# Where a four-layer spatial kernel scales its pointless columns: moved from the coherent scan to the point rows and the selection

## The diff under test

The streaming leaves coherent_scan. The columns 64 to 159 (EARLY = 6 pieces of PIECE = 16 columns for each half of the rows, 12 an image) are streamed in point_rows, with DVE in POOL's part. The columns 160 to 255, 12 pieces an image again, are streamed in select_points by POOL, between the fetch of the next image's rows and the wait for this image's indices. A piece is now half as large (0.5 MB, operations of 128x1024), and the two stages stream 96 each. In both, SP issues the loads and stores of the pieces; in the selection that is all that SP still does in its loop, and cx, mn, mb and mx are issued by ACT where it has made them. nrm is kept once in place of twice, so that ACT waits for the last image's transposes and for the store of mn before it writes there.

```diff
@@ point_rows, sync @@
-                for b in range(B):
+                def points(b):
                     if b >= 2:
                         sp.wait_ge(s_t, (b - 1) * (NT // 2))
                     sp.dma_start(x[:, b % 2, :, :],
                                  x3[b, :, 0:NPTS // C, :].rearrange("(r p) w c -> p r (w c)", p=P)).then_inc(s_x[b % 2], 16)
+
+                def store(n):
+                    sp.wait_ge(s_out, n + 1)
+                    sp.dma_start(piece(out, n), xt[:, n % 4, :]).then_inc(s_xs[n % 4], 16)
+
+                for b in range(min(B, 2)):
+                    points(b)
+                for b in range(B):
+                    for n in range(b * NPC, (b + 1) * NPC):
+                        if n >= 4:
+                            sp.wait_ge(s_xs[n % 4], 16 * (n // 4))
+                        sp.dma_start(xt[:, n % 4, :], piece(x3, n)).then_inc(s_xt[n % 4], 16)
+                        if n >= 2:
+                            store(n - 2)
+                    if b + 2 < B:
+                        points(b + 2)
...
@@ point_rows, vector @@
+                    nc.vector.tensor_scalar(s1[:, :, :], rb, 1.0, None, ALU.add)
+                    nc.vector.tensor_tensor(s0[:, :, :], rb, mb_, ALU.mult).then_inc(s_sc, 1)
+                    dve.wait_ge(s_sc, b + 1)
+                    for n in range(b * NPC, (b + 1) * NPC):
+                        dve.wait_ge(s_xt[n % 4], 16 * (n // 4 + 1))
+                        v = xt[:, n % 4, :]
+                        nc.vector.tensor_tensor(v, v, s1[:, :, :].rearrange("p w c -> p (w c)"), ALU.mult).then_inc(s_mul, 1)
+                        dve.wait_ge(s_mul, n + 1)
+                        nc.vector.tensor_tensor(v, v, s0[:, :, :].rearrange("p w c -> p (w c)"), ALU.subtract).then_inc(s_out, 1)
@@ select_points, gpsimd (stream(b) is the loop above with nc.gpsimd) @@
                 gather_rows(0)
+                pool.wait_ge(s_row, 16)
                 for b in range(B):
                     if b + 1 < B:
                         gather_rows(b + 1)
+                    stream(b)
                     pool.wait_ge(s_bi, b + 1)
-                    pool.wait_ge(s_cx, 16 * (b + 1))
+                    pool.wait_ge(s_cx[b % 2], 16 * (b // 2 + 1))
@@ select_points, scalar @@
                     if i == NT - 1:
+                        act.dma_start(cx[b].rearrange("(t p) h -> p t h", p=P), rows[:, b % 2, TM:NT, :]).then_inc(s_cx[b % 2], 16)
                         nc.scalar.activation(rn[:, :], ss[:, :], ACT.Sqrt).then_inc(s_root, 1)
...
-                            if b >= 2:
-                                act.wait_ge(s_mn[b % 2], 16 * (b // 2))
-                        last = nc.scalar.activation(nrm[:, b % 2, i, :], rows[:, b % 2, i, :], ACT.Copy, scale=rn[:, i:i + 1])
+                            if b:
+                                act.wait_ge(s_mn, 16 * b)
+                                act.wait_ge(s_te, b * (NT // 2))
+                        last = nc.scalar.activation(nrm[:, i, :], rows[:, b % 2, i, :], ACT.Copy, scale=rn[:, i:i + 1])
```

More of the change, by code:

```diff
@@ L1679, in point_rows, with piece @@
         s_store = [m.sem(f"store{j}") for j in range(2)]
+        s_row, s_sc, s_mul, s_out = m.sem("row"), m.sem("sc"), m.sem("mul"), m.sem("out")
+        s_xt = [m.sem(f"xt{j}") for j in range(4)]
+        s_xs = [m.sem(f"xs{j}") for j in range(4)]
+        def piece(t, n):
+            b, r, i = n // NPC, n % NPC // EARLY, n % EARLY
+            return t[b, r * P:(r + 1) * P, W0 + i * PIECE:W0 + (i + 1) * PIECE, :].rearrange("p w c -> p (w c)")
         with nc.Block() as block:
@@ L1694, in _ @@
                                  x3[b, :, 0:NPTS // C, :].rearrange("(r p) w c -> p r (w c)", p=P)).then_inc(s_x[b % 2], 16)
+                def store(n):
[12 more added lines that the diff above has]
+                        points(b + 2)
+                for n in range(B * NPC - 2, B * NPC):
+                    store(n)
+                for j in range(4):
+                    sp.wait_ge(s_xs[j], 16 * len(range(j, B * NPC, 4)))
             @block.tensor
@@ L1741, in select_points @@
     SQ = TM - 6
+    LATE = 1
+    W0 = NPTS // C + EARLY * PIECE
+    NR = (W - W0) // PIECE
+    NPC = 2 * NR
     with ExitStack() as ctx:
@@ L1759, in select_points @@
         s_g = [[m.sem(f"g{j}_{k}") for k in range(NT // KC)] for j in range(2)]
-        s_cx, s_mb = m.sem("cx"), m.sem("mb")
-        s_mn = [m.sem(f"mn{j}") for j in range(2)]
+        s_cx, s_mb = [m.sem(f"cx{j}") for j in range(2)], m.sem("mb")
+        s_mn = m.sem("mn")
         s_sq, s_root, s_rn, s_nrm = m.sem("sq"), m.sem("root"), m.sem("rn"), m.sem("nrm")
@@ L1764, in select_points, with piece @@
         s_top, s_bi, s_ch, s_g2, s_mbs = m.sem("top"), m.sem("bi"), m.sem("ch"), m.sem("g2"), m.sem("mbs")
+        s_row, s_sc, s_mul, s_out = m.sem("row"), m.sem("sc"), m.sem("mul"), m.sem("out")
+        s_xt = [m.sem(f"xt{j}") for j in range(4)]
+        s_xs = [m.sem(f"xs{j}") for j in range(4)]
+        def piece(t, n):
+            b, r, i = n // NPC, n % NPC // NR, n % NR
+            return t[b, r * P:(r + 1) * P, W0 + i * PIECE:W0 + (i + 1) * PIECE, :].rearrange("p w c -> p (w c)")
         ftf = ft.rearrange("b n h -> (b n) h")
@@ L1772, in _, with store @@
                 sp.dma_start(idx0[:, TM:NT], ctx_idx.rearrange("(t p) -> p t", p=P), allow_slow_non_contiguous=True).then_inc(s_const, 16)
[L1773 to L1786, removed]
+                sp.dma_start(srow[:, :, :, :].rearrange("p b q c -> p (b q c)"), spread(stats, [[1, B * 2 * C]])).then_inc(s_row, 16)
+                def store(n):
+                    sp.wait_ge(s_out, n + 1)
+                    sp.dma_start(piece(out, n), xt[:, n % 4, :]).then_inc(s_xs[n % 4], 16)
+                for n in range(B * NPC):
+                    if n >= 4:
+                        sp.wait_ge(s_xs[n % 4], 16 * (n // 4))
+                    sp.dma_start(xt[:, n % 4, :], piece(x3, n)).then_inc(s_xt[n % 4], 16)
+                    if n >= 2:
+                        store(n - 2)
+                for n in range(B * NPC - 2, B * NPC):
+                    store(n)
+                for j in range(4):
+                    sp.wait_ge(s_xs[j], 16 * len(range(j, B * NPC, 4)))
             @block.gpsimd
@@ L1858, in _ @@
                 scale_best(B - 1)
+                for j in range(min(B, 2)):
+                    act.wait_ge(s_cx[j], 16 * len(range(j, B, 2)))
+                act.wait_ge(s_mn, 16 * B)
+                act.wait_ge(s_mb, 32 * B)
             @block.tensor
```

114 lines of the change are left out of this document (50 added, 64 removed).

## The computation

```python
cos = jnp.einsum('bcm,bcn->bmn', msk_n, ctx_n)
maxc = cos.max(axis=-1)
amax = cos.argmax(axis=-1)
best = jnp.take_along_axis(ctx.transpose(0, 2, 1), amax[..., None], axis=1)
def step(prev, inp):
    mn, bst, mx = inp
    prev_n = prev / (jnp.linalg.norm(prev, axis=-1, keepdims=True) + EPS)
    d_ad = jnp.maximum(jnp.sum(mn * prev_n, axis=-1), 0.0)
    cur = (d_ad[:, None] * prev + mx[:, None] * bst) / (d_ad + mx + EPS)[:, None]
    return (cur, cur)
_, gen = jax.lax.scan(step, jnp.zeros((b, c), x.dtype), xs)
out = feats.at[:, :, mask_point_idx].set(gen.transpose(1, 2, 0))
x = x + out
```

## Baseline

| | us |
|---|---|
| median of 3 runs | 17322.93 (17317.54 to 17329.57) |
| the profiled execution, its own time | 17317.6 |
| its span, first to last instruction | 17314.9 |
| PE busy | 11319.6 (65%) |
| DVE busy | 10538.2 (61%) |
| ACT busy | 7801.7 (45%) |
| POOL busy | 5542.3 (32%) |
| point rows, selection | from about 12622 and 12809 |
| scan, finishing | from about 13738 and 16974 |

### Its profile

One profiled execution on the slowest core, in us unless ns is written; L12 is line 12 of the kernel. 1 busy time (PEld: TensorE's weight loads), 2 busy tenths in 40 slices (PEclk: granted clock), 3 DMA queues, 4 the chain that ended last, 5 costly groups with the idle time before them and its releaser, 6 DMA issues. The chain is left out here.

```text
span 17314.9 us, 298406 instructions
## 1 busy us (share of the span) xinstructions
PE 11319.6 (65%) x106498; PEld 8501.8 (49%) x106498; DVE 10538.2 (61%) x20160; ACT 7801.7 (45%) x13586; POOL 5542.3 (32%) x3307
## 2 busy tenths in 40 slices
PE   8795555999999997999999898666649600000002
PEld 3593333777777776888888887233324200000001
DVE  3115556777777775666666232267726699777773
ACT  5212323777777774555555223523445311444441
POOL 0003333555555551111111453034423399100001
PEclk9657877999999999999999999989879855555555
DMA  6665554111111111110000999765554455100007
GB/s 262 162 128 180 165 184 141 39 42 39 41 40 39 42 39 44 44 59 40 40 40 40 320 363 339 266 218 220 221 215 101 113 197 200 38 11 11 11 11 273
DMA packets 1260011, 2153.75 MB, mean 124 GB/s; under 512 B 95122, under 2 KB 938018, under 8 KB 1168418
## 3 DMA queue, kind: packets, MB, share of 16 engines
q1 hardware_dynamic: 872834, 1631.54, 28.7%
q10 hardware_dynamic: 365344, 446.77, 7.9%
q0 software_dynamic: 20608, 58.22, 1.1%
HBM read 1346.21 MB, written 790.14 MB: 123 GB/s over the span
## 5 line engine op out<-in xcount | busy, mean ns | idle before, releaser
L1008 POOL TENSOR_TENSOR la_s<-la_s,la_mx 128x512 f32<-128x512 f32 x2048 | 2093.1, 1043 | 1563.9 <-DVE la_mx L967 1563.6
L2162 PE MATMUL fp_tp<-fp_idn,fp_f 128*128 128x128 f32 x512 | 89.5, 350 | 3514.6 <-DMA fp_f<-ft 3497.1
L2162 PEld LDWEIGHTS fp_tp<-fp_idn,fp_f 128*128 128x128 f32 x512 | 81.2, 186 | 3523.4 <-issue 3307.1
L559 PE MATMUL i_fp<-i_v,i_kxm 128*128 128x512 f32 x2048 | 1084.3, 691 | 675.6 <-DVE i_xo L621 412.7
L1047 ACT ACTIVATE la_et<-la_pt 128x512 f32<-128x512 f32 x2048 | 1120.2, 598 | 821.3 <-PE la_pt L879 821.3
L879 PE MATMUL la_pt<-la_idn,la_s 128*128 128x128 f32 x8192 | 1171.0, 288 | 285.5 <-issue 185.1
L2034 ACT ACTIVATE cs_junk<-cs_num 8x256 f32<-8x256 f32 x1024 | 425.9, 416 | 1863.2 <-DVE cs_num L2097 1629.7
L967 DVE TENSOR_REDUCE la_mx<-la_s 128x16 f32<-128x1024 f32 x1024 | 1243.1, 1214 | 17.7
L657 POOL TENSOR_TENSOR i_acc<-i_acc,i_xo 128x4096 f32<-128x4096 f32 x112 | 993.7, 8872 | 718.5 <-DVE i_xo L621 457.6
L959 DVE TENSOR_TENSOR la_s<-la_ps,la_post 128x2048 f32<-128x2048 f32 x512 | 1168.0, 2281 | 29.6 <-PE la_ps L865 29.3
L695 ACT ACTIVATE i_sq<-i_xo 128x4096 f32<-128x4096 f32 x128 | 463.0, 3617 | 1478.6 <-DVE i_part L604 691.3
(11 more groups left out here) (245 smaller groups left out, 28454.2 us busy)
## 6 DMA issues: line engine op xcount, KB each, us to landing
f_xt<-in_x SPq DMA_DIRECT2D x128, 1024.0 KB, 8.0
i_xr<-in_x SPq DMA_DIRECT2D x64, 2048.0 KB, 8.2
x<-pj_o SPq DMA_DIRECT2D x64, 2048.0 KB, 10.1
f_xt<-x SPq DMA_DIRECT2D x128, 1024.0 KB, 13.9
i_xr<-x SPq DMA_DIRECT2D x64, 2048.0 KB, 12.0
x<-i_xo ACTq DMA_DIRECT2D x64, 2048.0 KB, 12.7
cs_xt<-x SPq DMA_DIRECT2D x96, 1024.0 KB, 6.8
out<-cs_xt SPq DMA_DIRECT2D x96, 1024.0 KB, 4.8
```

What stands on the lines that cost most here:

```text
L559: nc.tensor.matmul(fp[n % 4][:, :], kxm[:, r * P:(r + 1) * P], v[:, w0:w0 + WIN, :].rearrange("p w c -> p (w c)"), start=True, stop=True). ...
L1008: nc.gpsimd.tensor_tensor(sv, sv, mb, ALU.subtract).then_inc(s_sub, 1)
```

## Timing with the edit

Change in run time: -1.8%.

The changed kernel takes 17012.4 us (median of 4 runs, 17002.4 to 17019.0) against 17324.5 us: a ratio of 0.982, 95% interval 0.9803 to 0.9837. The point forecast, 16927 us, was 85 us too low; the range held. The profiled execution's span went from 17314.9 to 17000.7 us.

The account below looks back on a forecast made before the run. Stages run one after another, and the scan advances at POOL's pace while it streams. Scan -721, point rows +290 and selection +35 sum to -396 us, giving 16927 us; its own range 16870 to 17015, with rivals 16865 to 17120.

Parts of the forecast that it names:

- Scan, -721: Scan: with streaming removed, the part beside it falls from 1043.5 to 322.6 us, a gain of 721 us.
- the 128 slow steps become steps of 2.44 us: Scan: the 128 steps beside POOL's streaming, 8.15 us each, run at the unstreamed pace, 312.6 us in all.
- the 2.44 us holds the pauses between batches: Scan: the 2.44 us a step already includes pauses between batches, so nothing is added for them.
- a step above 2.5 us: Scan: a step that stays above 2.5 us was named as showing the forecast wrong.
- a selection at +110: Selection: upper bound of its cost, +110 us, with 15 us more POOL wait an image.
- Point rows, +290: Point rows: 96 loads and 96 stores, 100.7 MB at 365 GB/s, 276 us plus 14 guessed, cost 290 us.
- the guessed 14 us for point loads: Point rows: 14 us added for places where SP's queue has a 4 MB point load ahead of pieces.
- Pieces bound by latency: Point rows, rival: four buffers make each piece take 5.6 us; stage +461 us, kernel 17098 us; 12%.
- behind ft stores: Point rows, rival: every piece stands behind ACT's 4 MB store; stage +896 us, kernel 17533 us; 5%.
- Selection, +35: Selection: POOL's chain of 110.3 us an image exceeds PE's 104.4; with waits and moved issues, 35 us more.
- The 9 us let through: Selection: cx, mn, mb and mx issues moved from SP into ACT's bursts were taken to cost 9 us.
- Max searches in turns: Selection, rival: max searches also take turns with POOL; +195 us in place of +35, kernel 17087 us; 10%.

Follow-up runs that it names:

- 26 memsets: Changed kernel with 26 one-element vector-engine memsets ahead of the scan's loop, moving its code by 26 instructions; 16919.3 us in one run.

## Review

### Why the prediction was right, and where it missed

- **Scan, -721: mechanism right, size off, -618.4.** The long operations fell to 412 and 464 ns, as named. What failed is the step "the 128 slow steps become steps of 2.44 us", and with it "the 2.44 us holds the pauses between batches": it carried the old pace over to a loop that now lies elsewhere in DVE's code. The change takes nothing out of that loop but adds DVE's work of the point rows ahead of it. The placement of the loop cost 119.4 us (2617.6 less 2498.2; with 26 memsets 74.8 of them went); with that away the term is -737.8. The sign named for a wrong prediction, a step above 2.5 us, did come (2.56), by this cause and not by turns.
- **The range: partly luck.** The scan's term had no bounds of its own. 17012 stays under 17015, the forecast's upper end, only by the room left for a selection at +110, and that did not come.
- **Point rows, +290: right, 28 us too high.** The rate was 376 GB/s, above the 365 taken and just above the lower bound's 371, and the guessed 14 us for point loads were not needed. DVE's operations took 1225 ns against 1.15 us, hidden but for 10.2 us. Pieces bound by latency or behind ft stores are refuted by a DMA share of 1.00; loads landed in 6.4 us.
- **Selection, +35: right, +41.5.** The streaming, by POOL's chain (112.5 us an image against 110.3 forecast), costs 38.6 us of it, and ACT waited for fetched rows in the fifth, seventh and eighth image, 3.5 to 4.7 us each, where the forecast had the third or fourth on. The 9 us let through for the stores moved to ACT were too much: 2.9 with the single buffer, within what the stage varies.
- **Max searches in turns: refuted**, 3361 ns beside POOL's pieces. The section of the Trainium skill's "SBUF — State Buffer" that the prediction cites agrees with this. L2002, one input on 32 columns, went from 117 to 1743 ns; by that section it would have to run in a two-port mode, which no run shows.
- **The sum:** 103 us too much gain in the scan, 28 too little trust in the point rows, 6 too few in the selection: 81 us of the 85; the rest is in the finish and between span and median.

### What to carry to other kernels

Before a transfer or a helper engine's work is moved out of a chain of short steps, cut the helper's instructions: what the chain paid for here was the length of one of them, not their bytes. A change that only adds instructions ahead of a loop can slow that loop; look for "issue" time at a line nobody edited, and move the loop by a few dozen instructions before you explain it otherwise. A stop beside another wait is worth little until the other is gone, so try them together.

### What the runs showed of the hardware that was not expected

- Where a loop lies in DVE's code changed its pass by up to 119.4/32 = 3.7 us here, and the lost time stood on a grid of 128 instructions. At a jump back DVE stopped for about 3 us with 680 instructions in the loop as with 344; with ACT's issue out of the way, writing the loop out was worth 67 us, 2.2 for each of 31 jumps.
- POOL's operation over 128 columns takes 513 ns and that over 2048 takes 4650: sixteen small ones are 1.8 times the large one, and still the better choice.
- With a DMA share of 1 at either size, the point rows moved 376 GB/s with 512 KB pieces and 401 with 1 MB pieces.
